# VectorE's adds and masks in pieces, one gather ahead of the first barrier, and an earlier product at the end of pass 3

### Which function is being tuned?

```python
def _sage_conv(h, src, dst, Wl, bl, Wr, n):          # agg = segment mean of h[src] by dst
    agg = _mean_aggr(h, src, dst, n)
    return agg @ Wl.T + bl + h @ Wr.T

h = relu(_layernorm(x))
x = x + _sage_conv(relu(_sage_conv(h, src, dst, Wl1, bl1, Wr1, N)), src, dst, Wl2, bl2, Wr2, N)
h = relu(_layernorm(x))
edge_input = concatenate([h[src], edge_attr], -1)     # 25000 x (96 + 32)
messages = gelu(edge_input @ mW1 + mb1) @ mW2 + mb2
gates = sigmoid(gelu(edge_input @ gW1 + gb1) @ gW2 + gb2)
aggregated = segment_sum(messages * gates, dst, N)
update = gelu(concatenate([h, aggregated], -1) @ uW1 + ub1) @ uW2 + ub2
x = x + _layernorm(h + update) * ln_g + ln_b
```

### Which lines change?

The change has three parts.

- VectorE's longer instructions are cut. In pass 1 the mask of 128x512 becomes four of 128x128. In pass 2 each add of 128x384 becomes two of 128x192, for the edges and for both halves of the rows. In pass 3 the edges' add becomes two, and the rows' add of 128x768 becomes four of 128x192, where each waits for the one before.
- GpSimd issues one gather, whose data is not used, in the preparation, ahead of its memsets and behind the load of the indices. VectorE waits for it ahead of its first work with row numbers in pass 1.
- In pass 3 TensorE multiplies the edge sums of the last six units (`weigh`) at the start of its tick, ahead of the rows' first product; the semaphore counts for the shared bank follow that order.

```diff
--- before.py
+++ after.py
@@ -219,6 +219,7 @@
         s_order = sem("s_order")
         s_inversions = sem("s_inversions")
         s_flag = sem("s_flag")
+        s_primed = sem("s_primed")
         flag_f = sb("flag_f", [P, 1])
         flag_i = sb("flag_i", [1, 1], INT32)
         scr = [work[:, k * 256:k * 256 + EDGE_TILES] for k in range(3)]
@@ -273,6 +274,9 @@
                     instruction.then_inc(s_const_step, 1)
                     pool.wait_ge(s_const_step, step[0])
 
+                pool.wait_ge(s_edges, 48)
+                pool.indirect_dma_start(same[:, 0, 0:D], None, x, bass.IndirectOffsetOnAxis(ap=src_i[:, 0:1], axis=0))\
+                    .then_inc(s_primed, 16)
                 done(pool.memset(wl1[:, :], 0.0))
                 done(pool.memset(wl1[D:W, D:W], 1.0))
                 pool.memset(ones[:, :], 1.0).then_inc(s_const, 1)
@@ -338,6 +342,7 @@
             def _(pool):
                 unsorted = pool.value_load(flag_i[0:1, 0:1], min_val=0, max_val=EP)
                 with pool.If(unsorted > 0):
+                    pool.wait_ge(s_primed, 16)
                     pool.iota(frac_i, [[1, RANK_CHUNK]], base=0, channel_multiplier=0).then_inc(r_iota, 1)
                     pool.iota(index_i[:, :], [[P, EDGE_TILES]], base=0, channel_multiplier=1).then_inc(r_iota, 1)
                     pool.wait_ge(r_iota, 2)
@@ -656,6 +661,7 @@
                         done(nc.vector.tensor_copy(row_i[:, :], b[:, :]))
                         done(nc.vector.tensor_scalar(half_i[:, :], b[:, :], 2.0, 1.0, ALU.mult, ALU.add))
 
+                    dve.wait_ge(s_primed, 16)
                     number_rows()
 
                     def stats_of_rows(n):
@@ -693,10 +699,12 @@
                         return last
 
                     def mask_follows(u):
-                        here = by_tile(line[:, u % 3, 1:1 + Q * P])
-                        before = by_tile(line[:, u % 3, 0:Q * P])[:, :, 0:1]
-                        nc.vector.tensor_tensor(follows[:, u * Q:(u + 1) * Q, :], here,
-                                                before.broadcast_to([P, Q, P]), ALU.is_equal).then_inc(masked, 1)
+                        for k in range(Q):
+                            here = line[:, u % 3, 1 + k * P:1 + (k + 1) * P]
+                            before = line[:, u % 3, k * P:k * P + 1]
+                            last = nc.vector.tensor_tensor(follows[:, u * Q + k, :], here,
+                                                           before.broadcast_to([P, P]), ALU.is_equal)
+                        last.then_inc(masked, 1)
 
                     def step(new, old, summing, finished):
                         t = T + Q
@@ -947,15 +955,17 @@
                     def add(n, h):
                         p, s = lines(n), n % 3
                         dve.wait_ge(loaded[s], arrivals(n, 3))
-                        v = in_rows[0:p, s, :].rearrange("p (t d) -> p t d", t=T)[:, h * H:(h + 1) * H, :]
-                        nc.vector.tensor_tensor(v[:, :, 0:D], v[:, :, 0:D], v[:, :, D:2 * D],
-                                                ALU.add).then_inc(added, 1)
+                        for t in range(h * H, (h + 1) * H, 2):
+                            v = in_rows[0:p, s, :].rearrange("p (t d) -> p t d", t=T)[:, t:t + 2, :]
+                            last = nc.vector.tensor_tensor(v[:, :, 0:D], v[:, :, 0:D], v[:, :, D:2 * D], ALU.add)
+                        last.then_inc(added, 1)
 
                     def add_edges(u):
                         dve.wait_ge(gathered[u % 4], 16 * Q * use(u, 4))
-                        v = by_tile(edge_rows[:, u % 4, :])
-                        nc.vector.tensor_tensor(v[:, :, 0:D], v[:, :, 0:D], v[:, :, D:2 * D],
-                                                ALU.add).then_inc(edge_added, 1)
+                        for q in range(0, Q, 2):
+                            v = by_tile(edge_rows[:, u % 4, :])[:, q:q + 2, :]
+                            last = nc.vector.tensor_tensor(v[:, :, 0:D], v[:, :, 0:D], v[:, :, D:2 * D], ALU.add)
+                        last.then_inc(edge_added, 1)
 
                     def finish(u):
                         s = u % 4
@@ -1222,12 +1233,16 @@
                         p, s = lines(n), n % 3
                         dve.wait_ge(loaded[s], arrivals(n, 3))
                         v = rows_in(n)[0:p, :].rearrange("p (t d) -> p t d", t=T)
-                        nc.vector.tensor_tensor(by_tile(rows_in(n)[0:p, 0:T * D], T), v[:, :, 0:D], v[:, :, D:2 * D],
-                                                ALU.add).then_inc(rows_added, 1)
+                        x1 = by_tile(rows_in(n)[0:p, 0:T * D], T)
+                        for t in range(0, T, 2):
+                            if t:
+                                dve.wait_ge(rows_added, 4 * n + t // 2)
+                            nc.vector.tensor_tensor(x1[:, t:t + 2, :], v[:, t:t + 2, 0:D],
+                                                    v[:, t:t + 2, D:2 * D], ALU.add).then_inc(rows_added, 1)
 
                     def stats_of_rows(n):
                         p = lines(n)
-                        dve.wait_ge(rows_added, n + 1)
+                        dve.wait_ge(rows_added, 4 * n + 4)
                         for k in range(T):
                             last = nc.vector.bn_stats(bn[0:p, (n + ROWS_BEHIND) % 2, k, :],
                                                       rows_in(n)[0:p, k * D:(k + 1) * D])
@@ -1462,8 +1477,9 @@
                         pe.wait_ge(carried, Q * (u + 1))
                         if u >= 1:
                             pe.wait_ge(result, u)
+                        ahead = u + 6 >= UNITS
                         if u + 4 >= ROWS_BEHIND:
-                            pe.wait_ge(rows_copied, min(2 * (u + 4 - ROWS_BEHIND) + 1, 2 * STEPS))
+                            pe.wait_ge(rows_copied, min(2 * (u + 4 - ROWS_BEHIND) + (0 if ahead else 1), 2 * STEPS))
                         for k in range(Q):
                             last = nc.tensor.matmul(bank(OUT, 512)[:, k * D:(k + 1) * D],
                                                     aggs[0:D, s, k * P:(k + 1) * P], uw1e[:, :], start=True, stop=True)
@@ -1488,7 +1504,8 @@
                         pe.wait_ge(rows_cols, 2 * n + h + 1)
                         if n >= 1 and h == 0:
                             pe.wait_ge(rows_copied, 2 * n)
-                        weighed = min(n + ROWS_BEHIND - 4 + h, UNITS)
+                        ahead = n + 2 + ROWS_BEHIND >= UNITS
+                        weighed = min(n + ROWS_BEHIND - 4 + (1 if ahead else h), UNITS)
                         if weighed > 0:
                             pe.wait_ge(result, weighed)
                         if h == 1:
@@ -1502,9 +1519,10 @@
                     pe.wait_ge(ones_set, 3)
                     warm(9)
                     behind = ROWS_BEHIND
-                    ticks(UNITS, (2 + behind, lambda n: multiply_rows(n, 0)), (2, hide), (3, message), (1, turn),
-                          (6, weigh), (4, aggregate), (2 + behind, lambda n: multiply_rows(n, 1)),
-                          (1 + behind, turn_rows))
+                    ticks(UNITS, (6, lambda u: weigh(u) if u + 6 >= UNITS else None),
+                          (2 + behind, lambda n: multiply_rows(n, 0)), (2, hide), (3, message), (1, turn),
+                          (6, lambda u: weigh(u) if u + 6 < UNITS else None), (4, aggregate),
+                          (2 + behind, lambda n: multiply_rows(n, 1)), (1 + behind, turn_rows))
 
 
         def fourth_pass():
```

### What did one profiled run look like?

One profiled execution on the slowest core, in us unless ns is written; L12 is line 12 of the kernel. 1 busy time (PEld: TensorE's weight loads), 2 busy tenths in 40 slices (PEclk: granted clock), 3 DMA queues, 4 the chain that ended last, 5 costly groups with the idle time before them and its releaser, 6 DMA issues. The chain is left out here.

```text
span 1852.0 us, 30322 instructions
## 1 busy us (share of the span) xinstructions
PE 1445.4 (78%) x8976; PEld 1173.9 (63%) x8976; DVE 1110.0 (60%) x4786; ACT 999.6 (54%) x2550; POOL 1285.8 (69%) x1239
## 2 busy tenths in 40 slices
PE   3777898866838788788778399899889996877775
PEld 1556677655626667666566178687677785666664
DVE  3445777754413223233223388787777774999999
ACT  2555887754512122222222178788777884666665
POOL 5777777777777777777777777777777774443443
PEclk9777998977868878988888699999998997999998
DMA  9999999844359999997664368888777753989894
GB/s 250 263 257 278 274 258 275 236 130 128 89 174 291 281 306 302 287 292 221 199 214 129 90 206 270 270 272 274 247 253 259 247 187 123 345 321 324 307 325 173
DMA packets 379227, 445.73 MB, mean 241 GB/s; under 512 B 259052, under 2 KB 284908, under 8 KB 379000
## 3 DMA queue, kind: packets, MB, share of 16 engines
q1 hardware_dynamic: 334004, 363.14, 64.5%
q0 software_dynamic: 43904, 77.15, 14.7%
q10 hardware_dynamic: 1156, 3.50, 0.6%
HBM read 251.18 MB, written 195.78 MB: 241 GB/s over the span
## 5 line engine op out<-in xcount | busy, mean ns | idle before, releaser
L482 POOL DMA_INDIRECT third<-work,row_i x196 | 196.2, 1001 | 66.8 <-issue 56.7
L477 POOL DMA_INDIRECT work<-first,src_i x196 | 196.1, 1000 | 62.5 <-issue 58.2
L482 POOL DMA_INDIRECT first<-work,half_i x196 | 198.0, 1010 | 59.7 <-issue 58.5
L482 POOL DMA_INDIRECT second<-work,half_i x196 | 195.6, 998 | 59.7 <-issue 58.5
L477 POOL DMA_INDIRECT work<-second,src_i x196 | 193.4, 987 | 62.3 <-issue 57.9
L1630 POOL TENSOR_TENSOR rstd<-var_eps,minus_half 128x8 f32<-128x8 f32 x49 | 111.4, 2274 | 171.8 <-DVE var_eps L1686 171.8
L451 PE MATMUL psum<-ones,ident 128*128 128x512 f32 x350 | 176.7, 654 | 65.8 <-DVE work L1206 25.9
L766 ACT ACTIVATE work<-work,shift,rstd 128x96 f32<-128x96 f32 (+1 forms) x392 | 150.2, 455 | 104.6 <-DVE shift L735 104.6
L470 DVE SCALAR_TENSOR_TENSOR aggs<-follows,aggs,psum 97x128 f32<-97x128 uint8 x585 | 198.3, 339 | 1.7 <-PE psum L837 0.9
L1013 ACT ACTIVATE work<-psum 128x384 f32<-128x384 f32 (+1 forms) x98 | 45.5, 489 | 240.9 <-DMA second<-work 173.4
L477 POOL DMA_INDIRECT same<-in_x,src_i x128 | 125.5, 981 | 52.4 <-issue 52.1
(11 more groups left out here) (143 smaller groups left out, 3764.1 us busy)
## 6 DMA issues: line engine op xcount, KB each, us to landing
work<-in_x SPq DMA_DIRECT2D x96, 384.0 KB
work<-first SPq DMA_DIRECT2D x48, 768.0 KB
work<-second SPq DMA_DIRECT2D x41, 768.0 KB
first<-fill SPq DMA_DIRECT2D x25, 750.0 KB
second<-fill SPq DMA_DIRECT2D x25, 750.0 KB
third<-zeros SPq DMA_DIRECT2D x25, 750.0 KB, 14.8
first<-work SPq DMA_DIRECT2D x48, 384.0 KB, 9.1
second<-work SPq DMA_DIRECT2D x48, 384.0 KB
```

Of the source, the lines that this page charges most:

```text
L477: pool.indirect_dma_start(to[:, k, :], None, table, at).then_inc(done, 16)
L482: pool.indirect_dma_start(table, at, of[:, k, :], None).then_inc(done, 16)
```

### What were the times without the change?

| | |
|---|---|
| time before, median of 3 | 1858.0 us (1853.86 to 1858.93) |
| the profiled execution | 1853.65 us, span 1852.0 us |
| mean granted TensorE clock | 0.881 of full speed |
| busy: TensorE, VectorE, ScalarE, GpSimd | 78%, 60%, 54%, 69% |
| passes, about | 10 to 510, 525 to 1020, 1040 to 1555, 1555 to 1852 us |
| first work of the engines behind the first barrier | 10.4 us |

### What did the forecast say?

GpSimd, issuing 1,176 indirect DMAs almost without pause, was taken to set the pace in the first three passes. Pieces -14, start +4, pass 3's order and row adds -1, pass 4 untouched: -11 us, so 1847 us, range 1836 to 1861.

### What happened to the run time?

Slower: a run takes 1.2% more time than it did.

| | before | after |
|---|---|---|
| time, median of 6 runs each | 1859.32 us | 1881.63 us |
| lowest to highest | 1853.86 to 1861.86 | 1876.67 to 1884.68 |
| ratio | | 1.012, interval 1.0102 to 1.0137 |
| span of the profiled execution | 1852.0 us | 1875.1 us |

The account below looks back on a forecast made before the run.

Parts of the forecast that it names:

- The step that failed there: End of pass 3: VectorE waits 1.81 us for TensorE's product; weighing first removes two or three such waits, some 4 us.
- The gain term of -4 us: Pass 3, TensorE's weighing first: some 4 us saved; with 3 us given back by the four-piece row adds, net -1 us.
- the stall at up to 0.46 us: Pass 1: a gather across VectorE's 0.68 us mask took 1.40 us against 0.94 us undisturbed, so GpSimd is held back.
- the 11 us that were forecast for these two passes: Passes 1 and 2: GpSimd gets in between VectorE's pieces, saving 8 us in pass 1 and 3 us in pass 2.
- The term that was too small: Pass 3: GpSimd gets in between VectorE's pieces, saving 3 us, as the 0.56 us adds meet a DMA less often.
- The rival path named in the prediction: Back-to-back pieces hold GpSimd as one instruction does, start costs 6 us, pass 3 row adds 3 us: 1867 us; slower 0.13.

### Why was the prediction wrong?

It said 1847 us, 11 us faster. Measured were 1881.6 us, 22 us slower.

**The main cause is TensorE's new order at the end of pass 3.** The change multiplies (weighs) the edge sums of the last six units at the head of TensorE's tick, and the rows' product behind it needs the same PSUM bank, so it waits until VectorE has copied the sums out. VectorE's copy stands late in its step, behind the gates, the row adds, the statistics and three carries. TensorE therefore stood for 14.3 us in six waits, the longest 4.7 us, where before it had none for that copy; the chain through gelu and messages to VectorE's next step hangs behind it. With the old order put back into the changed kernel the ratio to before fell from 1.012 to 1.0026, about 17 us less. The order alone in the kernel before cost 0.75% (0.51 to 0.99%), 14 us. With that order kept, but VectorE's copy moved to the head of its step, the ratio was 1.0011 (0.9990 to 1.0033), and the waits fell from 12.5 to 5.2 us. From the last gather of pass 3 to its last scatter the traces show 58.0 us before, 74.3 us with the order alone, 60.5 us with the copy moved as well, and 77.2 us for the change.

**The clock falls behind the long waits.** In the steps ahead of the first wait TensorE worked almost without a break at a granted clock of 1.00, that is 2.4 GHz. Of the six waits of the change three are long, 4.66, 3.72 and 3.72 us, and three last 0.74 us. After the first the pairs of 128x512 products took 1.92 and 1.90 us, after the second 1.90 us and then 1.05 us again; the granted clock of the stretch around the first was 0.68. The Trainium skill, page "TensorE: Matmul & The Clock Gate", section "HAM oscillation — how this bites in real kernels", tells of a kernel in which TensorE waits for a transfer behind each tile and starts every next tile cold, at the lower clock. The trace agrees behind the three long waits and not behind the first two of 0.74 us, where the next product ran at the full clock (1.10 us). With the copy moved to the head of VectorE's step, the clock still fell behind the one wait of 1.33 us (1.65 and 1.92 us for the pairs), and at the next step, behind 0.74 us, they ran at 1.02 us. How much of the 14 to 17 us is the lower clock and how much the waits themselves was not measured and stays open.

**The step that failed there** read the end of pass 3 from VectorE's side alone. It saw VectorE wait 1.81 us for the weighed sums and took two or three such waits, 4 us, as the gain of an earlier product. It did not ask what TensorE's next instruction would wait for. Even on VectorE's side little was won: ahead of its last six copies it stood 12.1 us for the sums before and 11.0 us in the change. The gain term of -4 us was in truth +14 to +17 us.

**The long instructions do hold GpSimd, and the prediction's reading of that was right, if low; that GpSimd gets in between pieces was wrong without a pause.** The prediction put the stall at up to 0.46 us, from one gather. One that starts 0.11 us ahead of the 0.69 us mask took 1.62 us in the kernel before, against 0.94 us undisturbed, and ended 0.82 us behind the mask. One that starts as far ahead of the four back-to-back pieces, 0.89 us in all, took 1.83 us and ended 0.83 us behind the last piece. With a semaphore wait ahead of each piece but the first VectorE needed 1.26 us for the mask, but a DMA issue that met it took 1.25 us and ended before the last piece did. So the cut gave no gap, and the pieces only made VectorE's work longer.

Over the kernel, the pieces without waits in passes 1 and 2 cost about 6 us by difference: the change with the old order of TensorE took 4.8 us more than before, of which the early gather has +3.5 and the pieces of pass 3 have -4.5. Each of the three is known to about 2.5 us, so the 6 us are known to some 4 or 5 us only, and these pieces were not run alone. A small loss is likely and a gain like the forecast one is not there; in pass 2 the traces show it, 518.8 and 520.7 us with the pieces back to back and 513.6 to 517.6 us with whole adds. The same pieces with waits gave 11 us (ratio 0.9939, interval 0.9917 to 0.9961). So the 11 us that were forecast for these two passes were there to be had, but not by the change as written.

The Trainium skill, page "SBUF — State Buffer", section "SBUF: two separate sides", says that VectorE and GpSimd share one port pair as an exclusive lock that the one that starts first holds for a whole instruction, if VectorE's is in a two-port mode or has two SBUF inputs, the latter only against a GpSimd instruction that reads SBUF. By the same section GpSimd can't write the descriptors of its DMAs while VectorE runs a two-port instruction. The trace agrees that GpSimd is held by the mask, which has two SBUF inputs, by 0.68 us where a mask and an issue of 1.62 us met in the kernel before, and by 0.89 us across the four pieces; that the port is the reason no run here shows. That a row of back-to-back instructions acts like one is what these runs show.

**Pass 3's pieces did better than forecast.** The forecast was 3 us gained for GpSimd and 3 us given back by the longer row adds, nothing in sum. Alone these pieces made the kernel 0.24% faster (0.10 to 0.39%), 4.5 us, with 2 to 4 us given back behind the last gather. The term that was too small is GpSimd's: its DMA times in pass 3 summed to 9.7 us over the undisturbed ones, against 13.9 to 18.7 us in traces with the rows' add in one piece. The forecast went by adds of 0.56 us, but the rows' add there takes 0.95 us, and it is the one whose pieces carry waits.

**The early gather was right in sum and wrong in its path, so the sum is luck.** Forecast was +4 us: barrier 5 to 9 us later, GpSimd's start-up (from the barrier to its first gather) shrunk by 3 to 4 us. In the trace the barrier came 3.9 us later, the gather itself taking just 1.17 us, and the start-up shrank from 6.6 to 0.7 us, so the first gather of pass 1 came 2.1 us earlier, not later. Alone it still cost 0.19% (0.04 to 0.34%), 3.5 us, probably because the fills that the first scatter needs start behind the later barrier: all three kernels with the gather waited 3.9 to 4.6 us for them. One kernel without it waited 5.59 us too, so this way is not proven.

The parts: +14 us for the order, +3.5 for the gather and -4.5 for pass 3's pieces, each by its own run, and about +6 for the other pieces, by difference, make +19 of the 22 us. The rest lies within the intervals.

The rival path named in the prediction (pieces hold GpSimd as before, a start of 6 us, 3 us for the row adds, 1867 us) had the right direction for the pieces, and no part of it touched the order that cost most.

### What carries over to other kernels?

When an engine's instruction is moved ahead in a fixed order, look at what the instruction behind it then waits for, and where in the other engine's step that event stands: a product put first with its consumer's copy left late turned two overlapped engines into a chain. Where VectorE slows GpSimd's indirect DMAs, cutting its instructions gained in these runs only with a pause between the pieces; ask for the pause, and look at the total of GpSimd's DMA times per pass rather than at single stalls. A faster start of one engine may be worth nothing if its first dependent transfer is issued later.

### What did the runs show of the hardware that was not expected?

- Back-to-back VectorE instructions held GpSimd through all of them: 1.83 us for a DMA issue across 0.89 us of four pieces, 1.62 us across the whole mask of 0.69 us, 1.25 us across the same pieces with waits, which lasted 1.26 us. The issue ends well behind what VectorE ran, 0.82 us behind the mask and 0.83 us behind the last of the back-to-back pieces.
- GpSimd's first indirect DMA behind the first barrier came 6.6 us after the other engines' first work. With one indirect DMA done ahead of the barrier it came 0.7 us after. The early one itself showed 1.17 us, and no start-up of that size before it.
